# Latent attention's loop: value norm as a quadratic form, low output products a step later, all exps by head

## The chip, the core and the metric

One core of a Trainium2 chip runs the whole program. The metric is the device time of one execution in microseconds (us); every time below comes from the profile, the listed runs or an answer of the trace.

## The reference

The program is a small language-model tower: token embedding, retention, a mixture of experts, multi-head attention, and last a feed-forward layer made of latent attention. Only that last layer is touched. With B = 2 sequences of S = 1024 tokens, G = 8 groups, 16 heads a group, width D = 128, L = 100 latents:

```python
kc = jnp.einsum('bsd,bsl->bld', k, w).reshape(b, L, G, DQK)
vc = jnp.einsum('bsd,bsl->bld', v, w).reshape(b, L, G, DV)
qk = jnp.einsum('bsghd,blgd->bghsl', q, kc) * (1.0 / DQK ** 0.5)
att = jax.nn.softmax(qk, axis=-1)
z = jnp.einsum('bghsl,blgd->bsghd', att, vc).reshape(b, s, G * H * DV)
zn = _l2norm(z, G * H * DV) * wz_g1
h1 = jax.nn.silu(zn @ wz_w1 + wz_b1)
```

The norm of `z` is over all 128 heads of a token. Two more small layers follow.

## The kernel before, in words

`latent` has a setup block (`early`, lines 1371 to 1667) and the loop (`late`, from 1669). A block begins only when every engine has left the one before it.

**Setup.** Token weights are made, then per group the keys `kcT` and values `vcT` (PE line 1516, DVE line 1643). For the norm, values with latents on partitions are made in four 100x512 products (PE 1535), completed on DVE (1657), and split into a high part (ACT 1568) and a low part (DVE 1661) in `vc`. Splitting a number into two rounded parts and adding the products of the parts is how this kernel gets its precision: three products, high x high, high x low, low x high (`PARTS`). The first share (below) is made last (PE 1542, ACT 1571, DVE 1666).

**Loop.** Heads go in "fives" (26 of them a sequence, the last with three heads; QH = 5). For one five, `wk` (wq times the keys) turns scores into one product, and `share` (the values times the gain times w1) turns the output into one product, so `z` itself is needed only for its norm. A step `n` is one head of a five for half a sequence (512 tokens); K = 512 steps, ten for a five. Every engine has its own list of work over `n` from -8 on, written out by hand, and executes it strictly in that order:

- PE, per step: `score` (1 of 4 tiles of 128 tokens x 5 heads, three matmuls of 500 columns into one of two banks of `ps_s`, line 2236), the next five's `wk` and `share` pieces in the bank that is free just then (2243, 2252), `add` (output, six matmuls of 512 columns into `ps_h`, 2286), `turn` (four transposes of the next step's attention into `ps_t`, 2265), `reduce_heads` (z, three matmuls of 512 columns into `ps_z`, 2297). In a full five the fifth head's rows are spread over the other four, so that step has no `add`.
- DVE: `shift` (maximum of a tile, 1899; for two tiles of four also the subtraction, 1906), `total` (sum 1913, reciprocal 1915), `low` (low part of the transposed attention, 1921), the low parts of `wk` and `share` (1934, 1940), `mean_wq` (1926, first sequence only).
- ACT: `exponentials` (whole tile where DVE subtracted, 2089; else by head out of PSUM with the maximum as bias, five instructions, 2097), `copy_last` (2108), `high` (rounded copy of the transposes, 2118), `square` (of z, 2125), high parts of `wk` and `share`.
- POOL: `weight` (attention = exps times reciprocal, 1854), `add_squares` (1867), and products for wq and the values (1829, 1836, 1844).
- SP: loads of the next weights and moves of `share` rows.

`ps_t` and `ps_z` are one bank each: `turn(n+1)` waits until `low(n)` has read, and `reduce_heads(n)` until the square of n-1 has read. Scores have three buffers in SBUF (`sc`, k % 3). While the second sequence runs, the first one's small layers are done in between ("tail", steps given by `MIDDLE`).

## Time and profile before

| | |
|---|---|
| three runs | 2964.38, 2971.10, 2971.51 us; median 2971.1 |
| profiled execution | 2967.45 us |
| its span, first to last instruction | 2965.7 us |
| mean granted TensorE clock | 0.965 of full speed |
| loop, first score to last z | 1269.5 to 2942 us of the span |

In the rows, PE is TensorE's matmuls, PEld its weight loads, DVE VectorE, ACT ScalarE, POOL GpSimd, SP SyncE. A row of a timeline gives start, duration, engine, line, operation, output and inputs, and xN where N instructions in succession are merged: its duration runs from the first one's start to the last one's end. PE's matmuls are pipelined and their ends are modelled.

### The profile page before, as it was taken

Reading aid. Unit: us, or ns where it says so; the run is one execution under the profiler, and the core shown is the slowest. Engines: PE = TensorE matmul, PEld = TensorE weight load, DVE = VectorE, ACT = ScalarE, POOL = GpSimd, SP = SyncE. Lnnn points to the kernel's source line nnn. Section 1 sums busy time; section 2 is a strip of 40 time slices with the busy share of each in tenths; the row PEclk is TensorE's granted clock in tenths of the full one; section 3 lists DMA queues with packets and bytes.
Section 4 is the critical chain, followed back from the end, with each engine's and each line's share of the span. In section 5 each row is a group of like instructions: output and inputs, shape, how many; then the busy total and the mean of one; then the engine's idle time right before and its main releaser. Section 6 shows DMA issues by size and latency. Waiting matters only on the chain.

```text
span 2965.7 us, 45312 instructions
## 1 busy us (share of the span) xinstructions
PE 2757.2 (93%) x14694; PEld 2262.0 (76%) x14726; DVE 2142.6 (72%) x3759; ACT 1855.5 (63%) x4190; POOL 2065.5 (70%) x1502
## 2 busy tenths in 40 slices
PE   4699796979999999689999999999999999999998
PEld 3477565867888888568888888888787887888886
DVE  4699896447666676577777777777677777877765
ACT  2688684436666665256666666666666666666664
POOL 7599694007777777257777777777687777777773
PEclk8799897989999999789999999999999999999998
DMA  2222120000000000101111111011011110111100
GB/s 85 62 82 65 59 62 29 1 29 1 1 1 1 1 1 1 65 34 35 46 36 37 43 36 46 33 36 44 34 35 41 38 35 33 41 45 36 45 22 8
DMA packets 46856, 102.77 MB, mean 35 GB/s; under 512 B 10788, under 2 KB 24892, under 8 KB 45984
## 3 DMA queue, kind: packets, MB, share of 16 engines
q1 hardware_dynamic: 45088, 96.73, 9.8%
q0 software_dynamic: 1536, 3.15, 0.4%
q8 instruction: 121, 1.98, 0.3%
q14 instruction: 111, 0.91, 0.1%
HBM read 80.17 MB, written 1.05 MB: 27 GB/s over the span
## 4 chain that ended last, share of the span: by engine, by line
PE 51%; issue 2%; DVE 2%; POOL 1%; ACT 1%; POOLq 0%; ACTq 0%; DVEq 0%
PE lat_ps_h L2286 18%; PE lat_ps_z L2297 11%; PE lat_ps_s L2236 9%; PE lat_ps_t L2265 7%; PE lat_ps_s L2252 3%; PE lat_ps_s L2243 2%; POOL lat_zz L1867 1%; DVE latm_attT L1921 0%; ACT latm_sc L2097 0%; DVE latm_top L1899 0%; DVE lat_share L1940 0%; PE lat_ps_s L2339 0%; DVE latm_tot L1913 0%; ACT lat_share L2139 0%; POOL latm_att L1854 0%
## 5 line engine op out<-in xcount | busy, mean ns | idle before, releaser
L1854 POOL TENSOR_TENSOR latm_att<-latm_sc,latm_tot 128x500 f32<-128x500 f32 (+1 forms) x416 | 421.5, 1013 | 413.9 <-DVE latm_tot L1915 402.1
L2286 PE MATMUL lat_ps_h<-latm_attT,lat_share 125*128 125x512 f32 (+1 forms) x2472 | 670.4, 406 | 5.4 <-ACT latm_attT L2118 3.1
L1867 POOL TENSOR_TENSOR lat_zz<-lat_zz,lat_zsq 128x512 f32<-128x512 f32 x507 | 657.9, 1298 | 16.8 <-ACT lat_zsq L2125 9.3
L2118 ACT CAST latm_attT<-lat_ps_t 125x512 fp32r<-125x512 f32 (+1 forms) x512 | 302.0, 590 | 500.5 <-PE lat_ps_t L2265 500.5
L2286 PEld LDWEIGHTS lat_ps_h<-latm_attT,lat_share 125*128 125x128 f32 (+1 forms) x2472 | 464.4, 189 | 116.5 <-DVE latm_attT L1921 7.1
L1921 DVE TENSOR_TENSOR latm_attT<-lat_ps_t,latm_attT 125x512 fp32r<-125x512 f32 (+1 forms) x512 | 352.4, 688 | 233.6 <-ACT latm_attT L2118 232.5
L2297 PE MATMUL lat_ps_z<-latm_attT,lat_vc 100*128 100x512 f32 x1536 | 484.8, 424 | 0.0
L1055 POOL TENSOR_SCALAR mha_probs<-mha_probs,mha_inv 128x1024 f32<-128x1024 f32 x128 | 364.7, 2850 | 112.3 <-DVE mha_inv L1276 112.1
L2236 PE MATMUL lat_ps_s<-lat_wk,lat_xr 128*128 128x500 f32 (+1 forms) x1248 | 352.4, 391 | 11.4 <-PEq L97 4.8
L372 POOL TENSOR_TENSOR ret_probs<-ret_probs,ret_shared 128x1024 f32<-128x1024 f32 x128 | 305.7, 2425 | 40.3 <-ACT ret_probs L580 40.3
L2265 PEld LDWEIGHTS lat_ps_t<-ident,latm_att 128*125 128x125 f32 (+1 forms) x2048 | 284.5, 175 | 64.0 <-POOL latm_att L1854 16.7
L2125 ACT ACTIVATE lat_zsq<-lat_ps_z 128x512 f32<-128x512 f32 x512 | 312.1, 609 | 13.3 <-PE lat_ps_z L2297 5.4
L2265 PE MATMUL lat_ps_t<-ident,latm_att 128*125 128x128 f32 (+1 forms) x2048 | 314.9, 276 | 1.8 <-DVE latm_attT L1921 1.7
L1899 DVE TENSOR_REDUCE latm_top<-lat_ps_s 128x5 f32<-128x500 f32 (+1 forms) x416 | 278.1, 669 | 24.1 <-PE lat_ps_s L2236 4.9
L2236 PEld LDWEIGHTS lat_ps_s<-lat_wk,lat_xr 128*128 128x128 f32 x1248 | 236.2, 191 | 69.1 <-issue 7.4
L1913 DVE TENSOR_REDUCE latm_tot<-latm_sc 128x5 f32<-128x500 f32 (+1 forms) x416 | 272.9, 656 | 2.4 <-ACT latm_sc L2089 2.3
L2097 ACT ACTIVATE latm_sc<-lat_ps_s,latm_top 128x100 f32<-128x100 f32 x1024 | 264.9, 359 | 6.8 <-DVE latm_top L1899 6.8
L2297 PEld LDWEIGHTS lat_ps_z<-latm_attT,lat_vc 100*128 100x128 f32 x1536 | 251.7, 190 | 22.3
L1210 ACT CAST mha_probsT<-mha_psT 128x512 fp32r<-128x512 f32 x256 | 138.0, 590 | 155.3 <-PE mha_psT L1123 154.1
L1283 DVE TENSOR_TENSOR mha_probsT<-mha_psT,mha_probsT 128x512 fp32r<-128x512 f32 x256 | 164.7, 685 | 95.7 <-ACT mha_probsT L1210 95.7
L1107 PE MATMUL mha_psS<-mha_keys,mha_xr 128*128 128x512 f32 x768 | 209.1, 407 | 1.2 <-ACT mha_probs L1201 1.2
L1138 PE MATMUL mha_psO<-mha_probsT,mha_v 128*128 128x512 f32 x768 | 201.2, 398 | 0.2 <-issue 0.2
(371 smaller groups left out, 4785.9 us busy)
## 6 DMA issues: line engine op xcount, KB each, us to landing
lat_w_in<-in_w_fives SPq DMA_DIRECT2D x52, 640.0 KB, 4.2
lat_wq_in<-in_wq_fives SPq DMA_DIRECT2D x52, 320.0 KB, 2.9
ret_shared<-in_decay SPq DMA_DIRECT2D x16, 960.0 KB, 5.0
lat_share<-lat_share SPq DMA_DIRECT2D x200, 50.0 KB
ret_qk_head<-ret_qk_parts SPq DMA_DIRECT2D x256, 32.0 KB, 2.0
moe_w<-in_W SPq DMA_DIRECT2D x2, 1024.0 KB, 4.8
ret_xpos<-in_xpos_q SPq DMA_DIRECT2D x1, 1024.0 KB, 5.1
ret_xpos<-in_xpos_k SPq DMA_DIRECT2D x1, 1024.0 KB, 8.5
```

Of the source, the lines that this page charges most:

```text
L372: nc.gpsimd.tensor_tensor(probs[:, k % 4].rearrange("p (j s) -> p j s", j=TB), probs[:, k % 4].rearrange("p (j s) -> p j s", j=TB), decay[ ...
L1055: nc.gpsimd.tensor_scalar(probs[:, step % 4], probs[:, step % 4], inv[:, step % TB:step % TB + 1], None, ALU.mult).then_inc(s["normed"], 1)
L1854: nc.gpsimd.tensor_tensor(att[:, k % SLOTS].rearrange("p (j l) -> p j l", j=QH)[:, 0:n, 0:L], sc[:, u, 0:n * L].rearrange("p (j l) -> p j ...
L1867: nc.gpsimd.tensor_tensor(dst, dst, zsq[:, n % 2], ALU.add).then_inc(s["zz_added"], 1)
L1899: e.tensor_reduce(top[:, k % 2, 0:n], src, AX.X, ALU.max, negate=True).then_inc(s["topped"], 1)
L1921: e.tensor_tensor(attT[0:w, n % 2, 1], ps_t[0:w, :], attT[0:w, n % 2, 0].bitcast(F32), ALU.subtract).then_inc(s["attT_ready"], 1)
L2118: e.copy(attT[0:w, n % 2, 0], ps_t[0:w, :]).then_inc(s["attT_high"], 1)
L2125: e.activation(zsq[:, n % 2], ps_z[:], ACT.Square).then_inc(s["squared"], 1)
L2236: mm = e.matmul(ps_s[:, k % 2, cols], xr[:, x_part, tile * P:(tile + 1) * P], wk[:, q % 2, w_part, cols], start=(i == 0), stop=(i == 2))
L2265: mm = e.transpose(ps_t[0:w, i * P:(i + 1) * P], att[:, (k + i) % SLOTS, j * ROWS:j * ROWS + w], ident[:])
L2286: mm = e.matmul(ps_h[:, f, c, :], share[0:w, q % 2, w_part, cols], attT[0:w, n % 2, a_part], start=(n % NS in (0, QH) and (a_part, w_part) ...
L2297: mm = e.matmul(ps_z[:], vc[:, v_part, group(q, j)], attT[0:L, n % 2, a_part], start=(i == 0), stop=(i == 2))
```

## The change

1. The squared norm of z is computed as a quadratic form in the attention weights. The setup makes, per sequence and group, the 100x100 Gram matrix of the values (`gram`). Half of what rounding leaves over of its diagonal is subtracted along rows and columns (`move_diagonal`); `linear` gives it back, since a row's weights sum to one. `forms` holds the doubled matrix's rounded part and, for the rounded weights, a triangle of it with the low parts. In the loop `reduce_heads` has two matmuls (rounded weights, low part of the weights), and in place of ACT's `square` DVE's `weigh` computes (product + linear) times the rounded weights. The sums over 128 partitions become sums over 100.
2. On PE, `add` is split: the two low products of step n-1 come in iteration n, then the transposes of n+1, then the four high products of n. z of n-1 comes first.
3. All four score tiles of a block go through exps by head from PSUM; one in four (`summing`) also sums on ACT. Sums and copies have their own steps (`totalled_at`, `copied_at`).
4. The parts of `wk` and `share` are split one iteration later on ACT and DVE; a bank goes back when it is next needed (`returned`).

```diff
-                        for b in range(B):
-                            mm = e.matmul(spare[1][0:L, 2 * B * L + b:2 * B * L + b + 1], wsv[0:1, b * L:(b + 1) * L], ones[0:1, 0:1],
-                                          start=True, stop=True)
-                        mm.then_inc(wsl_made, 1)
...
+                def gram(i):
+
+                    for j in range(4):
+                        mm = e.matmul(gram_bank(i)[:, j * L:(j + 1) * L], vcT[:, 4 * i + j], vcT[:, 4 * i + j], start=(j == 0), stop=False,
+                                      skip_group_check=True)
+                    mm.then_inc(gram_made, 1)
+
+                def move_diagonal(nth, i):
+
+                    e.wait_ge(shift_ready, START + nth + 1)
+                    for j in range(4):
+                        dst, low = gram_bank(i)[:, j * L:(j + 1) * L], shifts[:, 4 * i + j]
+                        e.matmul(dst, low, ones[0:L, 0:L], start=False, stop=False, skip_group_check=True)
+                        mm = e.matmul(dst, ones[0:L, 0:L], low, start=False, stop=True, skip_group_check=True)
+                    mm.then_inc(form_made, 1)
...
-                for b in range(B):
-                    for half in range(2):
-                        i = 2 * b + half
-                        if i == 2:
-                            e.wait_ge(wsl_ready, START + 1)
-                        cols = slice((G + 4 * half) * D, (G + 4 * half + 4) * D)
-                        e.matmul(spare[(2, 3, 0, 1)[i]][0:L, :], uv[:, b * L:(b + 1) * L], wkv[:, cols], start=True,
-                                 stop=True).then_inc(vc_made, 1)
+                gram(0)
+                gram(2)
+                e.wait_ge(kv_ready, START + 2 * G)
+                gram(1)
+                gram(3)
...
+                for nth, i in enumerate(GRAMS):
+                    move_diagonal(nth, i)
```
The setup's new work on DVE, ACT and POOL, and the loop:

```diff
+                four = lambda a: a.unsqueeze(1).to_broadcast([L, 4, L])
+                for nth, i in enumerate(GRAMS):
+                    e.wait_ge(halved, START + nth + 1)
+                    nc.gpsimd.tensor_tensor(shifts[:, fours(i)], four(ident[0:L, 0:L]), minus_half[:, fours(i)].unsqueeze(2).to_broadcast([L, 4, L]),
+                                            ALU.mult).then_inc(shift_ready, 1)
+                for nth, i in enumerate(GRAMS):
+                    e.wait_ge(form_high, START + nth + 1)
+                    nc.gpsimd.tensor_tensor(upper[:, fours(i)], forms[:, 1, fours(i)].bitcast(F32), four(halves[:, 0]), ALU.mult).then_inc(upper_ready, 1)
...
-                for b in range(B):
-                    e.wait_ge(vc_ready, START + 2 * b + 2)
-                    e.copy(vc[:, 0, b * G:(b + 1) * G].rearrange("l g d -> l (g d)"), vc_full[:, b]).then_inc(v_high, 1)
...
+                for nth, i in enumerate(GRAMS):
+                    e.wait_ge(form_made, START + nth + 1)
+                    e.activation(forms[:, 1, fours(i)].rearrange("l g m -> l (g m)"), gram_bank(i), ACT.Copy, scale=2.0).then_inc(form_high, 1)
...
                 e.wait_ge(s["wk_high"], START + 1)
                 e.tensor_tensor(wk[:, 0, 1], bank(0)[:, 0:HL], wk[:, 0, 0].bitcast(F32), ALU.subtract).then_inc(s["wk_ready"], 1)
...
+                four = lambda a: a.unsqueeze(1).to_broadcast([L, 4, L])
+                for nth, i in enumerate(GRAMS):
+                    mine = fours(i)
+                    e.wait_ge(gram_made, START + nth + 1)
+                    c.then(e.tensor_tensor(work[:, mine], gram_view(i), four(ident[0:L, 0:L]), ALU.mult))
+                    c.then(e.tensor_reduce(diag_full[:, mine], work[:, mine], AX.X, ALU.add))
+                    c.then(e.tensor_copy(diag_high[:, mine], diag_full[:, mine]))
+                    c.then(e.tensor_tensor(linear[:, mine], diag_full[:, mine], diag_high[:, mine].bitcast(F32), ALU.subtract))
+                    e.tensor_scalar(minus_half[:, mine], linear[:, mine], -0.5, None, ALU.mult).then_inc(halved, 1)
...
                                     ALU.subtract).then_inc(s["share_ready"], 1)
+                for nth, i in enumerate(GRAMS):
+                    mine = fours(i)
+                    e.wait_ge(form_high, START + nth + 1)
+                    c.then(e.scalar_tensor_tensor(work[:, mine], gram_view(i), 2.0, forms[:, 1, mine].bitcast(F32), ALU.mult, ALU.subtract))
+                    c.then(e.tensor_tensor(work[:, mine], work[:, mine], four(halves[:, 1]), ALU.mult))
+                    e.wait_ge(upper_ready, START + nth + 1)
+                    e.tensor_tensor(forms[:, 0, mine], work[:, mine], upper[:, mine], ALU.add)
```
```diff
-            direct = lambda k: k % 4 >= 2
-            summing = lambda k: False
+            direct = lambda k: True
+            summing = lambda k: k % 4 == 2
             shifts_to = lambda k: sum(1 for i in range(k + 1) if not direct(i))
             sums_to = lambda k: sum(1 for i in range(k + 1) if not summing(i))
-            finished = lambda n: [k - 1 for k in scored(n) if k > 0] + [KT - 1] * (n == scored_at[KT - 1] + 1)
+            later = lambda offsets: list(itertools.accumulate(
+                (n + (1 if k >= 4 and heads_in(k - k % 4 - 4) < QH else offsets[k % 4]) for k, n in enumerate(scored_at)), max))
+            totalled_at = later((1, 3, 1, 1))
+            copied_at = list(map(max, totalled_at, later((2, 3, 2, 2))))
+            totalled = lambda n: [k for k in range(KT) if totalled_at[k] == n]
+            copying = lambda n: [k for k in range(KT) if copied_at[k] == n]
...
+                    if not summing(k):
+                        e.tensor_reduce(tot[:, u, 0:n], sc[:, u, 0:n * L].rearrange("p (j l) -> p j l", j=n), AX.X, ALU.add).then_inc(s["summed"], 1)
+                        e.wait_ge(s["summed"], START + sums_to(k))
                     e.reciprocal(tot[:, u, 0:n], tot[:, u, 0:n]).then_inc(s["inv_ready"], 1)
...
+                def weigh(n):
+
+                    q, half, j = steps[n]
+                    mine = group(q, j)
+                    e.wait_ge(s["z_ready"], START + n + 1)
+                    if n >= 2:
+                        e.wait_ge(s["zz_added"], START + n - 1)
+                    e.scalar_tensor_tensor(zsq[0:L, n % 2], ps_z[0:L, :], linear[:, mine:mine + 1], attT[0:L, n % 2, 0].bitcast(F32),
+                                           ALU.add, ALU.mult).then_inc(s["z_weighed"], 1)
...
+                def low_piece(n):
+
+                    if n in wk_at:
+                        low_wk(wk_at[n], spare_bank(n))
+                    if n in share_at:
+                        low_share(*share_at[n], spare_bank(n))
```
```diff
+                for n in range(-LEAD, END + 1):
+                    if 0 <= n < K:
+                        low(n)
+                    if 1 <= n <= K:
+                        weigh(n - 1)
...
+                    if needed_by(n):
+                        low_piece(n - 1)
+                    for k in scored(n):
                         shift(k)
...
+                    for k in totalled(n):
+                        total(k)
+                    if not needed_by(n):
+                        low_piece(n - 1)
...
-                    for k in finished(n)[-1:]:
-                        total(k)
-                    if 0 <= n + 1 < K:
-                        low(n + 1)
...
-
-                def square(n):
-
-                    e.wait_ge(s["z_ready"], START + n + 1)
-                    if n >= 2:
-                        e.wait_ge(s["zz_added"], START + n - 1)
-                    e.activation(zsq[:, n % 2], ps_z[:], ACT.Square).then_inc(s["squared"], 1)
...
+                    if n - 1 in wk_at:
+                        high_wk(wk_at[n - 1], spare_bank(n - 1))
+                    if n - 1 in share_at:
+                        high_share(*share_at[n - 1], spare_bank(n - 1))
                     if 0 <= n + 1 < K:
                         high(n + 1)
-                    for k in scored(n)[:-1]:
+                    for k in scored(n):
                         exponentials(k)
-                        copy_last(k - 1)
-                    for k in scored(n)[-1:]:
-                        exponentials(k)
-                    if 0 <= n < K:
-                        square(n)
-                    for k in finished(n)[-1:]:
+                    for k in copying(n):
                         copy_last(k)
```
```diff
-                    e.wait_ge(s["attT_high"], START + n + 1)
-                    for a_part, w_parts in ((0, (0, 1)), (1, (0,))):
-                        if a_part == 1:
-                            e.wait_ge(s["attT_ready"], START + n + 1)
-                        for f in range(2):
-                            for w_part in w_parts:
-                                cols = slice(j * FF2 + f * P, j * FF2 + (f + 1) * P)
-                                mm = e.matmul(ps_h[:, f, c, :], share[0:w, q % 2, w_part, cols], attT[0:w, n % 2, a_part],
-                                              start=(n % NS in (0, QH) and (a_part, w_part) == (0, 0)),
-                                              stop=(n + 1 == half_done(q // NQ, c) and a_part == 1), skip_group_check=True)
-                    mm.then_inc(s["added"], 1)
+                    e.wait_ge(s["attT_high"] if a_part == 0 else s["attT_ready"], START + n + 1)
+                    for f in range(2):
+                        for w_part in ((0, 1), (0,))[a_part]:
+                            cols = slice(j * FF2 + f * P, j * FF2 + (f + 1) * P)
+                            mm = e.matmul(ps_h[:, f, c, :], share[0:w, q % 2, w_part, cols], attT[0:w, n % 2, a_part],
+                                          start=(n % NS in (0, QH) and (a_part, w_part) == (0, 0)),
+                                          stop=(n + 1 == half_done(q // NQ, c) and a_part == 1), skip_group_check=True)
+                    if a_part == 1:
+                        mm.then_inc(s["added"], 1)
...
-                    e.wait_ge(s["squared"], START + n)
+                    e.wait_ge(s["z_weighed"], START + n)
                     e.wait_ge(s["attT_ready"], START + n + 1)
-                    for i, (v_part, a_part) in enumerate(PARTS):
-                        mm = e.matmul(ps_z[:], vc[:, v_part, group(q, j)], attT[0:L, n % 2, a_part], start=(i == 0), stop=(i == 2))
+                    for part in range(2):
+                        mm = e.matmul(ps_z[0:L, :], forms[:, part, group(q, j)], attT[0:L, n % 2, part], start=(part == 0), stop=(part == 1))
                     mm.then_inc(s["z_ready"], 1)
...
-                    for made in (n - 2, n - 1):
-                        if made >= -LEAD and free_from(made) == n:
-                            free_spare(made)
+                    if 1 <= n <= K:
+                        reduce_heads(n - 1)
+                    for made in returned.get(n, ()):
+                        free_spare(made)
                     for k in scored(n):
                         score(k)
-                    if n in wk_at or n in share_at:
+                    if 1 <= n <= K:
+                        add(n - 1, 1)
+                    if 0 <= n + 1 < K:
+                        turn(n + 1)
+                    if 0 <= n < K:
+                        add(n, 0)
+                    if n in spare_of:
                         free_scores(last_scored(n) - (1 if scored(n) else 0))
...
-                        if any(due(n, stage) for stage in ("norm", "wide", "power", "result")):
-                            free_scores(last_scored(n) - (1 if scored(n) else 0))
                         tail(n)
-                    if 0 <= n < K:
-                        add(n)
-                    if 0 <= n + 1 < K:
-                        turn(n + 1)
-                    if 0 <= n < K:
-                        reduce_heads(n)
```

## Rows read from the trace of the kernel before

**Rows 1.** Page, part 1: busy us (share of the span) and instructions of each engine.
```profile
PE 2757.2 (93%) x14694; PEld 2262.0 (76%) x14726; DVE 2142.6 (72%) x3759; ACT 1855.5 (63%) x4190; POOL 2065.5 (70%) x1502
```
**Rows 2.** Windows: stretch, its length, busy us of each engine, granted clock, DMA share, GB/s.
```profile
1345.64:1377.14 31.50, 31.50 (x164) 26.17 (x163) 24.10 (x45) 21.64 (x57) 24.58 (x24) 1.00 0.11 39
...
2100.00:2600.00 500.00, 493.87 (x2523) 405.85 (x2522) 380.02 (x695) 331.37 (x849) 369.19 (x322) 0.99 0.11 38
```
**Rows 3.** Waits in the loop: who waited for whom, total us, times, longest us.
```profile
ACT latm_attT L2118 <- PE lat_ps_t L2265: 500.5, 409, 4.8
...
DVE latm_attT L1921 <- ACT latm_attT L2118: 232.5, 386, 3.1
...
PEld lat_ps_t L2265 <- POOL latm_att L1854: 16.7, 50, 0.8
```
**Rows 4.** Timeline: one step of the loop.
```profile
1355.58 0.60 PE L2265 MATMUL lat_ps_t<-ident,latm_att 128*125 128x128 f32 x4
...
1355.93 0.94 PE L2297 MATMUL lat_ps_z<-latm_attT,lat_vc 100*128 100x512 f32 x3
...
1356.22 0.59 ACT L2118 CAST latm_attT<-lat_ps_t 125x512 fp32r<-125x512 f32 x1 [0.69 <-PE lat_ps_t L2265]
...
1356.70 1.29 ACT L2097 ACTIVATE latm_sc<-lat_ps_s,latm_top 128x100 f32<-128x100 f32 x5
1356.72 0.85 PE L2236 MATMUL lat_ps_s<-lat_wk,lat_xr 128*128 128x500 f32 x3
1356.84 0.69 DVE L1921 TENSOR_TENSOR latm_attT<-lat_ps_t,latm_attT 125x512 fp32r<-125x512 f32 x1 [0.97 <-ACT latm_attT L2118]
1356.93 1.29 POOL L1867 TENSOR_TENSOR lat_zz<-lat_zz,lat_zsq 128x512 f32<-128x512 f32 x1
...
1357.40 1.56 PE L2286 MATMUL lat_ps_h<-latm_attT,lat_share 125*128 125x512 f32 x6
1357.60 0.68 DVE L1899 TENSOR_REDUCE latm_top<-lat_ps_s 128x5 f32<-128x500 f32 x1
...
1358.91 0.66 DVE L1913 TENSOR_REDUCE latm_tot<-latm_sc 128x5 f32<-128x500 f32 x1
...
1359.61 0.19 DVE L1915 RECIPROCAL latm_tot<-latm_tot 128x5 f32<-128x5 f32 x1
```
**Rows 5.** Groups in the loop: line, tiles, count, then busy us and mean ns.
```profile
L2125 ACT ACTIVATE lat_zsq<-lat_ps_z 128x512 f32<-128x512 f32 x512 | 312.1, 609 | 13.3 <-PE lat_ps_z L2297 5.4 <-POOL lat_zz L1867 0.8
...
L1906 DVE TENSOR_TENSOR latm_sc<-lat_ps_s,latm_top 128x500 f32<-128x500 f32 (+1 forms) x208 | 139.5, 671 | 7.2
...
L2089 ACT ACTIVATE latm_sc<-latm_sc 128x500 f32<-128x500 f32 (+1 forms) x208 | 128.2, 618 | 9.7 <-DVE latm_sc L1906 9.7
...
L1926 DVE TENSOR_REDUCE lat_wq_sum<-lat_wq 128x5 f32<-128x640 f32 x25 | 20.3, 811 | 1.3 <-POOL lat_wq L1829 1.3
```
**Rows 6.** Timeline: the end of the setup, and its accumulating exps.
```profile
1227.10 1.15 ACT L1555 ACTIVATE latw_xp<-latw_wT,latw_st 100x1024 f32<-100x1024 f32 x1
1228.15 0.19 ACT L1555 ACTIVATION_READ_ACCUMULATOR latw_xp<-latw_wT,latw_st 100x1 f32 x1
1228.24 0.95 ACT L1559 ACTIVATE latw_w_tok<-latw_w_tok 128x400 f32<-128x400 f32 x2
...
1230.93 0.57 DVE L1596 TENSOR_TENSOR latw_w_tok<-lat_ps_t,latw_tk 128x400 f32<-128x400 f32 x1
...
1257.88 1.25 PE L1527 MATMUL lat_ps_h<-lat_kcT,lat_wq 128*128 128x100 f32 x10
...
1260.44 0.74 DVE L1657 SCALAR_TENSOR_TENSOR latw_hidT<-latw_bv_row,latw_wsl,lat_ps_t 100x512 f32<-100x512 f32 x1
...
1262.41 2.32 PE L1542 MATMUL lat_ps_h<-lat_w_in,lat_vcg 128*100 128x256 f32 x10
...
1265.61 1.61 DVE L1666 TENSOR_TENSOR lat_share<-lat_ps_h,lat_share 100x512 fp32r<-100x512 f32 x3
...
1269.57 2.84 PE L2236 MATMUL lat_ps_s<-lat_wk,lat_xr 128*128 128x500 f32 x6 [4.84 <-PEq L97]
```

137 lines of the change are left out of this document (64 added, 73 removed).

## Prediction

> **What bounds the kernel now.** I read the page first, then the windows, then waits, then one step of the timeline. The page shows TensorE busy for 93% of 2965.7 us [rows 1]; since matmul ends are modelled, that alone proves little. The windows say where it is full. A "five" (five heads, 10 steps of the latent loop) repeats every 31.50 us, and within it PE has no gap at the full granted clock, while DVE is busy 24.10 us, ACT 21.64 and POOL 24.58 [rows 2]. The list of waits agrees: ACT and DVE wait for PE and for each other, PE for almost nothing (16.7 us in the whole loop) [rows 3]. DVE's 232.5 us wait for ACT's copy is a wait that costs nothing today, but it matters later.
>
> The timeline of one step shows what the 3.22 us consist of, from start to start: transposes 0.35 us, three z matmuls 0.79, three score matmuls 0.68, six output matmuls 1.40 [rows 4]. Six output matmuls end 1.56 us after the first starts, and one takes about 0.396, so they follow each other every (1.56 - 0.396) / 5 = 0.233 us. This spacing, not the listed duration, is what a removed matmul gives back.
>
> **The change, part by part.**
> *Two z matmuls instead of three.* `reduce_heads` runs in 512 steps; 512 x 0.233 = 119.3 us of PE, or 31.50 - 2.33 = 29.17 us per five, if PE stays full. The first z matmul costs more (0.79 less two spacings of 0.233 is 0.32) because it follows the transposes; now the high output products follow them and inherit that extra, so only one plain spacing is saved. The Trainium skill ("TensorE: Matmul & The Clock Gate", Back-to-back issue gap) puts a sustained 512-column matmul at about 131 ns; by it the 512 would give 67 us and the sum below would be about 2920. The row measures this very stream, so 0.233 it is.
>
> *The square moves from ACT to DVE.* The 512 squares leave ACT (0.61 us each [rows 5]) and 512 `weigh` calls, a scalar_tensor_tensor over 100x512 from PSUM, join DVE. The nearest row is one of the same form in the setup: 0.74 us [rows 6]. DVE loses the subtraction of two tiles in four (0.67 us [rows 5]) and the sum of one tile in four (0.66 [rows 4]). Per five: 24.1 - 4 x 0.67 - 2 x 0.66 + 10 x 0.74 = 27.5 us, 94% of 29.17. That is tight, but below.
>
> *All exps by head.* ACT loses ten squares (6.1) and four whole-tile exps (4 x 0.62 [rows 5]) and gains four tiles of five exps (4 x 1.29 [rows 4]). Two tiles per five also accumulate. A read of the accumulator follows its exp, and the next exp starts 0.09 us after the read [rows 6]: 10 x 0.09 at least, 10 x 0.19 (the read's length) at most. ACT: 21.6 - 6.1 - 2.5 + 5.2 + 0.9 = 19.1 us (20.1 at most). The PSUM bank of a score tile is now released after its exps rather than after the subtraction, some 0.6 us later; its next use is two tiles on, at least two steps, which covers it.
>
> *POOL* keeps its work; an add over 100 partitions instead of 128 is taken at the same 1.29 us [rows 4], since no row shows it shorter. 24.6 of 29.2 us.
>
> *The order on PE.* In a step: two z matmuls of the step before (0 to 0.47 us), scores (to 1.15), low products of the step before (to 1.62), transposes of the step after (to 1.97), high products (to 2.99). Two waits could hurt. First, z must not overwrite `ps_z` before `weigh` has read it: its z_ready comes at about 0.63, `weigh` ends near 1.4, and the next z starts at 2.99, so 1.6 us are spare. Second, the next transposes need `low` to have read `ps_t`. Today transposes to end of `low` is 1356.84 + 0.69 - 1355.58 = 1.95 us [rows 4]; if nothing else is in the way, `low` would end 3.57 us into the step, and the next transposes start at 1.62 + 2.99 = 4.61. But `low` stands on DVE's queue behind `weigh`, the maximum, the sum and the reciprocal: 0.66 + 0.74 + 0.68 + 0.70 (the sum until the reciprocal may start [rows 4]) + 0.19 = 2.97, so it ends near 3.7 instead. 0.9 us are spare. Behind `low` wait the transposes, and behind those everything else on PE; that is the step on which the forecast hangs. Steps without scores are shorter on PE (about 2.3 us) but also on DVE (no maximum, no sum).
>
> *Where the cover is thin.* In 25 fives DVE also sums wq (0.81 us and a small one, about 1.0 [rows 5]) in a step that has a low share too. Followed through, `low` then ends about level with the transposes: 0.2 us each, 5 us in all; between 0 and 25. While the first batch's tail runs (2100 to 2600), PE is idle 6.1 us already [rows 2], because of long DVE stretches; with less room I take 5 us more (0 to 20).
>
> *Setup.* Gone are eight value matmuls and their DVE and ACT work; in come 16 Gram products, 12 small DVE steps, POOL products and 32 products that move the diagonal. One full-precision product is two PE instructions, 0.125 us each (ten in 1.25 [rows 6]): the Grams take 4 us from about 1259, the first share 2.3 (its row now), the diagonal 64 x 0.125 = 8 us, to about 1273.3. DVE's diagonals (0.57 for 400 elements [rows 6], twice, and three small ones, 1.8 per quarter) finish at about 1268, ahead of that. Then the last quarter's ACT copy 0.57 and DVE's 0.74 + 0.57 + 0.57: the block ends near 1276. Now it ends at 1267.2, and the loop begins 2.3 us behind [rows 6]. So +9 us. If PE fell to half its clock there, the diagonal would take 8 us more: +17; if the quarters overlap better, +6. The DMA of `halves` replaces that of `bv_row` in the same place on SP, long before use.
>
> *Lead-in and end.* Transposes ahead of wk's products help the first step, later banks hurt: 0, within 3 us.
>
> **Sum.** The profiled execution took 2967.5 us, 1.7 more than its span and 3.6 less than the median of the runs. 2967.5 - 119.3 + 9 + 5 + 5 = 2867, so 2868 us. With the bounds (setup +6 to +17, stalls 0 to 45, ends within 3) this case spans 2851 to 2913.
>
> **Rivals.**
> 1. *PE still leads, but DVE's queue costs it time in each step.* At 94% a queue in fixed order has little room to recover from late scores or late copies. If 0.1 to 0.2 us per step is lost, 51 to 102 us of the gain go: about 2905 to 2960. For it: DVE already spends 0.45 us per step (232.5 / 512) waiting for ACT's copy. Against: 0.9 us spare per step.
> 2. *POOL and the weighing exclude each other.* If `weigh` and POOL's instructions could not run side by side, a five would need 24.6 + 7.4 = 32.0 us, beyond today's 31.5; with setup that is about 3000. If only the adds excluded it (10 x 1.29 of POOL's time, so that about half is met), some 30.5: 2967.5 - 50 + 9 = 2926. Against it: `low`, also with one operand in PSUM and one in SBUF, took 0.69 us with an add on POOL beside it, which took its usual 1.29 [rows 4]. The Trainium skill ("SBUF — State Buffer", two separate sides) states such an exclusive lock between POOL and a DVE instruction with two SBUF inputs; by that rule `weigh`, with one input in PSUM, is free, and the trace agrees for `low`.
> 3. *Slower: DVE's wait for ACT stays.* The place is `low`, first in DVE's step, waiting for ACT's copy of the transposes. If that wait stays at 4.5 us per five in place of being filled, DVE needs 27.5 + 4.5 = 32.0 us, 0.5 more than now: 50 x 0.5 + 9 + 5, about 3006. It decides when DVE's busy time and its waits together pass 31.5, that is, with over 4 us of waiting kept. For it: the copy comes late in DVE's order on every step today. Against: `weigh` stands where that gap is, and the transposes now come before the high products, so that the copy starts earlier relative to the next need.
> 4. *No change:* rival 1 at full size, with 0.25 us lost per step, cancels the gain.
>
> **How the numbers follow.** PE stays the bound: 0.70, 2851 to 2913. Rival 1: 0.18. Rival 2: 0.03 (half of it faster). Rival 3: 0.05. No change: 0.04. A measurement here tells about 0.3% (9 us) from no change. Faster is 0.70 + 0.18 + 0.015, with the last steps between rounded, 0.90; same 0.04; slower 0.06. The range from 2846 to 2920 takes the first case with its bounds and the lighter part of rival 1, about 0.8.
>
> **What would show it.** Right: a five of about 29.2 us with PE without gaps; 1024 z matmuls with spacing 0.233; `weigh` at 0.74 us x 512; DVE's wait for ACT's copy cut to well under half; the loop starting 9 us later. Wrong: PE's weight loads for the transposes waiting for `low` by tens of us in all (rival 1); `weigh` or POOL's adds well above 0.74 and 1.29 (rival 2); DVE's wait still above 200 us and a five of 31 or more (rival 3); a z spacing that gives back other than 0.233 per matmul.

## The result and the profile after

The changed kernel takes 2905.8 us (median of nine runs, 2891.3 to 2910.8) against 2968.3 us of the kernel before in the same comparison: ratio 0.979, interval 0.977 to 0.981, 62 us saved where 99 to 103 were forecast. Its profiled execution took 2898.1 us, with a span of 2896.0; that of before spanned 2965.7, so between the two profiles 69.7 us are gone.

Windows of the changed kernel: a five of the first half (steps 100 to 109), a clean five of the second half (steps 416 to 425), and the stretch with the first sequence's tail.

```profile
core 0: us, PE busy (x) PEld busy (x) DVE busy (x) ACT busy (x) POOL busy (x), PEclk, DMA share, GB/s
1589.45:1618.89 29.44, 29.30 (x154) 23.79 (x153) 26.41 (x48) 20.31 (x73) 24.27 (x22) 1.00 0.12 42
2572.74:2601.71 28.97, 28.97 (x153) 23.84 (x152) 25.83 (x47) 20.27 (x73) 24.16 (x22) 1.00 0.12 42
2100.00:2600.00 500.00, 470.20 (x2428) 380.23 (x2427) 435.42 (x776) 321.46 (x1123) 383.06 (x333) 0.99 0.11 38
```

The second row answers to the 31.50 us of [rows 2]: 28.97, PE without a gap at the full granted clock, DVE at 89%. The first is half a microsecond longer, and PE has a gap of 0.14 us in it. In the third PE idles 29.8 us; before it was 6.1.

The waits of the changed loop (who waited for whom: us in total, times, longest), and its new groups:

```profile
DVE latm_attT L1973 <- ACT latm_attT L2186: 45.4, 119, 2.7
DVE lat_zsq L1982 <- POOL lat_zz L1918: 24.1, 49, 1.5
PEld lat_ps_t L2321 <- DVE latm_attT L1973: 23.4, 32, 3.8
```

```profile
L1982 DVE SCALAR_TENSOR_TENSOR lat_zsq<-lat_ps_z,lat_linear,latm_attT 100x512 f32<-100x512 f32 x510 | 382.0, 749 | 118.1 <-PE lat_ps_z L2351 78.6 <-POOL lat_zz L1918 24.1
L2165 ACT ACTIVATION_READ_ACCUMULATOR latm_sc<-lat_ps_s,latm_top 128x1 f32 x507 | 109.1, 215 | 0.0
L1988 DVE TENSOR_REDUCE lat_wq_sum<-lat_wq 128x5 f32<-128x640 f32 x24 | 19.5, 811 | 0.0
L1990 DVE SCALAR_TENSOR_TENSOR lat_wq_shift<-lat_wq_sum,lat_bq 128x5 f32<-128x5 f32 x24 | 10.4, 432 | 0.8
```

DVE's wait for ACT's copy fell from 232.5 us [rows 3] to 45.4, and `weigh` costs 0.749 us, as forecast. But the transposes now wait for the low part, 23.4 us by the weight loads' row, and the instruction of the last line, 128x5 elements only, takes 0.432 us on average.

To see where time went, the loop is cut at the starts of the transposes of its 512 steps. Each figure is the difference of two such starts in one profile (us):

| kernel | to step 0 | 0-245 | 246-405 | 406-485 | 486-510 | rest of the span | clean five |
|---|---|---|---|---|---|---|---|
| before | 1286.1 | 774.3 | 536.5 | 252.0 | 87.1 | 29.7 | 31.50 |
| after | 1293.0 | 725.1 | 525.6 | 231.9 | 89.9 | 30.4 | 28.99 |
| before, two z | 1283.5 | 725.5 | 516.1 | 235.9 | 87.6 | 29.0 | 29.49 |
| after, third z | 1291.4 | 768.2 | 549.6 | 249.5 | 93.2 | 30.7 | 31.19 |
| after, all sums on ACT | 1295.0 | 732.6 | 528.0 | 236.8 | 89.0 | 31.9 | 29.60 |
| after, no sums on ACT | 1281.9 | 734.8 | 530.6 | 231.9 | 88.3 | 30.6 | 28.99 |
| old norm, three z | 1282.3 | 768.6 | 537.8 | 250.4 | 89.1 | 30.8 | 31.30 |
| old norm, two z | 1282.6 | 725.4 | 521.3 | 232.4 | 86.4 | 31.7 | 29.05 |
| transposes last | 1294.5 | 752.7 | 549.6 | 244.9 | 97.4 | 29.1 | 30.61 |
| Newton on GpSimd | 1296.9 | 724.9 | 511.7 | 232.0 | 90.2 | 30.2 | 29.00 |
| mean earlier | 1294.3 | 741.2 | 529.9 | 231.9 | 89.9 | 30.1 | 28.99 |
| three moves | 1291.6 | 724.2 | 507.1 | 231.9 | 90.1 | 30.0 | 28.98 |
| three moves, old norm, two z | 1283.8 | 718.6 | 502.9 | 232.4 | 86.4 | 31.7 | 29.05 |
| three moves, wq's shift on GpSimd | 1284.4 | 714.6 | 509.9 | 231.9 | 90.0 | 30.2 | 28.99 |

The clean five is the column 406-485 divided by eight; "three moves" are told further down. Had every five of the loop (51.1 of them) gained the clean 2.51 us, 128 us would be gone. Steps 406 to 485, the measure, gained theirs by definition. Against that ideal, steps 0 to 245 lost 12.5 us (774.3 - 725.1 = 49.2 of 61.7), the first sequence's tail, 246 to 405, lost 29.3 (10.9 of 40.2), the last steps 9.1; the setup added 6.9 and the end 0.7: -128.3 + 12.5 + 29.3 + 9.1 + 6.9 + 0.7 = -69.8. That is the whole difference; the experiments ask why the first half and the middle fall short.

### The profile page after: what moved, and what is told of

It is laid out like the page before. It is cut to its first block, busy times and chain, and to the rows that moved or that the text cites. A ratio compares the mean times of both kernels' runs of the same rounds, so it can differ in the third digit from the quotient of the medians.

```text
span 2896.0 us, 45559 instructions
## 1 busy us (share of the span) xinstructions
PE 2648.5 (91%) x14266; PEld 2153.4 (74%) x14298; DVE 2283.2 (79%) x3984; ACT 1784.8 (62%) x5008; POOL 2068.4 (71%) x1510
## 4 chain that ended last, share of the span: by engine, by line
PE 47%; DVE 6%; issue 2%; POOL 0%; ACT 0%; POOLq 0%; DVEq 0%; ACTq 0%
PE lat_ps_h L2339 18%; PE lat_ps_s L2292 8%; PE lat_ps_t L2321 8%; PE lat_ps_z L2351 7%; PE lat_ps_s L2308 4%; PE lat_ps_s L2299 2%; DVE lat_zsq L1982 1%; DVE lat_share L2002 1%; DVE latm_attT L1973 1%; DVE latm_top L1950 1%; DVE lat_wq_sum L1988 1%; DVE latm_inv L2022 0%; PE lat_ps_s L2393 0%; ACT latm_sc L2165 0%; POOL lat_zz L1918 0%
## 5 line engine op out<-in xcount | busy, mean ns | idle before, releaser
L2339 PE MATMUL lat_ps_h<-latm_attT,lat_share 125*128 125x512 f32 (+1 forms) x2472 | 747.2, 411 | 0.0
L1918 POOL TENSOR_TENSOR lat_zz<-lat_zz,lat_zsq 100x512 f32<-100x512 f32 x507 | 657.6, 1297 | 43.0 <-DVE lat_zsq L1982 24.1
L2165 ACT ACTIVATE latm_sc<-lat_ps_s,latm_top 128x100 f32<-128x100 f32 x2048 | 564.8, 356 | 40.4 <-DVE latm_top L1950 40.0
L2339 PEld LDWEIGHTS lat_ps_h<-latm_attT,lat_share 125*128 125x128 f32 (+1 forms) x2472 | 437.5, 190 | 71.9
L1982 DVE SCALAR_TENSOR_TENSOR lat_zsq<-lat_ps_z,lat_linear,latm_attT 100x512 f32<-100x512 f32 x512 | 383.5, 749 | 118.6 <-PE lat_ps_z L2351 79.0
L1973 DVE TENSOR_TENSOR latm_attT<-lat_ps_t,latm_attT 125x512 fp32r<-125x512 f32 (+1 forms) x512 | 349.3, 682 | 51.4 <-ACT latm_attT L2186 45.4
L2351 PE MATMUL lat_ps_z<-latm_attT,lat_forms 100*100 100x512 f32 x1024 | 357.5, 430 | 0.0
L2321 PEld LDWEIGHTS lat_ps_t<-ident,latm_att 128*125 128x125 f32 (+1 forms) x2048 | 286.5, 175 | 84.1 <-DVE latm_attT L1973 23.4
L2292 PEld LDWEIGHTS lat_ps_s<-lat_wk,lat_xr 128*128 128x128 f32 x1248 | 234.5, 191 | 124.9 <-DVE lat_share L2002 30.1
L1965 DVE TENSOR_REDUCE latm_tot<-latm_sc 128x5 f32<-128x500 f32 (+1 forms) x312 | 204.5, 655 | 0.1
L2351 PEld LDWEIGHTS lat_ps_z<-latm_attT,lat_forms 100*100 100x100 f32 x1024 | 166.9, 168 | 50.0 <-issue 1.5
```

The source lines that it names most:

```text
L1918: nc.gpsimd.tensor_tensor(dst, dst, zsq[0:L, n % 2], ALU.add).then_inc(s["zz_added"], 1)
L1973: e.tensor_tensor(attT[0:w, n % 2, 1], ps_t[0:w, :], attT[0:w, n % 2, 0].bitcast(F32), ALU.subtract).then_inc(s["attT_ready"], 1)
L1982: e.scalar_tensor_tensor(zsq[0:L, n % 2], ps_z[0:L, :], linear[:, mine:mine + 1], attT[0:L, n % 2, 0].bitcast(F32), ALU.add, ALU.mult).the ...
L2165: bend = e.activation(sc[:, k % 3, mine], ps_s[:, k % 2, mine], ACT.Exp, bias=top[:, k % 2, j:j + 1], accum_out=tot[:, k % 3, j:j + 1] if ...
L2292: mm = e.matmul(ps_s[:, k % 2, cols], xr[:, x_part, tile * P:(tile + 1) * P], wk[:, q % 2, w_part, cols], start=(i == 0), stop=(i == 2))
L2321: mm = e.transpose(ps_t[0:w, i * P:(i + 1) * P], att[:, (k + i) % SLOTS, j * ROWS:j * ROWS + w], ident[:])
```

## Experiments

Ratios are to the kernel before on the same chip, with a 95% interval.

### What one z matmul is worth

```diff
-for part in range(2):
-    mm = e.matmul(ps_z[0:L, :], forms[:, part, group(q, j)], attT[0:L, n % 2, part], start=(part == 0), stop=(part == 1))
+for i, (part, a_part) in enumerate(((0, 0), (1, 1), (1, 0))):
+    mm = e.matmul(ps_z[0:L, :], forms[:, part, group(q, j)], attT[0:L, n % 2, a_part], start=(i == 0), stop=(i == 2))
```

> The changed kernel with a third product added to the value norm in each of the 512 steps (the high form times the high weights is added a second time, so the norm is another number; nothing else differs). Theory (the clean loop is bound by TensorE at 28.97 us per five): each step grows by one matmul spacing, 0.233 us, five 31.3 us, total 2906 + 119 = about 3025 us (3000 to 3040). Rival (VectorE's queue sets the 28.97, since it also shows almost no gap from one low to the next): TensorE's extra 0.233 us falls into waits for VectorE, total under 2966 us (less than +60).

```diff
-for i, (v_part, a_part) in enumerate(PARTS):
-    mm = e.matmul(ps_z[:], vc[:, v_part, group(q, j)], attT[0:L, n % 2, a_part], start=(i == 0), stop=(i == 2))
+for i, (v_part, a_part) in enumerate(PARTS[:2]):
+    mm = e.matmul(ps_z[:], vc[:, v_part, group(q, j)], attT[0:L, n % 2, a_part], start=(i == 0), stop=(i == 1))
```

> The kernel before with two z matmuls instead of three in each step (the product of the low value latents with the high weights is left out of the norm); squares stay on ScalarE, the order of the steps stays. Theory (removed matmuls pay their spacing where VectorE has room, and the changed kernel lost 30 to 40 us because VectorE has none): 2968 - 119 = about 2849 us (2835 to 2865), five 29.0 to 29.2 in the whole loop, and the steps 256 to 405 lose under 30 us against the clean fives. Rival (the old order of steps would not have given the spacing back, and the new order is what earned the gain): 2905 us or more.

Measured: the third z 2986.0 us (1.008, 1.005 to 1.011); two z in the kernel before 2873.9 us (0.970, 0.967 to 0.973). Windows of a clean five (steps 416 to 425), first of the changed kernel with a third z:

```profile
2640.30:2671.51 31.21, 31.21 (x163) 25.58 (x162) 25.90 (x47) 20.30 (x72) 24.30 (x22) 1.00 0.11 39
```

then of the kernel before with two:

```profile
2554.63:2584.14 29.51, 29.35 (x154) 24.35 (x153) 22.68 (x42) 21.36 (x57) 24.40 (x22) 1.00 0.11 38
```

PE is full in the first, and a clean five grows by 2.20 us, 0.220 per matmul: TensorE sets the clean loop, not DVE's queue, although DVE has little idle time there. Over the whole kernel the third z costs 80 us rather than 119: its spacing is smaller, and part of the loss hides under the longer steps (the first half's 768.2 is 31.2 per five, as the clean one; the middle grows by 24.0 where 16 x 2.20 = 35.2 would be full price).

Both expectations of a total missed. The second run is a surprise: leaving out one z matmul in the *old* kernel saves 91 us, and the changed kernel, with all else it does, only 62. Without the matmul's gain the change would cost time. Something in it loses about 30 us by the medians; between the two profiles of the table it is 18 us (2896.0 against 2877.6), 9.5 of it ahead of the loop, where the forecast had 9, and 9.5 in the middle.

### Is it VectorE's load?

```diff
-summing = lambda k: k % 4 == 2
+summing = lambda k: True
```

> The changed kernel with the sums of the exponentials of all four tiles taken by ScalarE's accumulator (of one tile in four before); VectorE loses six sums of 0.67 us per five, ScalarE gains 30 accumulations of 0.09 to 0.2 us. Theory (TensorE sets the clean five, VectorE's full queue costs 11 us by wq's mean and 28 us in the first sequence's tail): the clean five stays 28.9 to 29.0 us, most of these 39 us come back, 2906 - 30 = about 2876 us (2860 to 2890). Rival A (VectorE sets the clean five too): five under 28.5 us and total under 2850 us. Rival B (ScalarE's copies of the transposes now stand behind longer exps): five above 29.2 us, total 2920 us or more.

```diff
-summing = lambda k: k % 4 == 2
+summing = lambda k: False
```

> The changed kernel with no sum on ScalarE: VectorE sums all four tiles, 2 x 0.66 = 1.3 us more per five. Theory (VectorE's queue has 1 to 2 us left per five, spread over two of ten steps, so that the step that gets the sum runs over): 0.5 to 1.3 us per five, 25 to 65 us more, about 2950 us (2930 to 2975). Rival (VectorE is not near the bound, TensorE alone is): 2915 us or less.

Measured: all sums on ScalarE 2917.0 us (0.984, 0.982 to 0.987), none 2908.9 us (0.983, 0.980 to 0.985). Both theories fell: 4 us less per five on DVE (22.0 instead of 25.8) do not help, and two sums more do not move the clean five (28.99). Taking the load off even hurts. The wait of DVE's low part for ACT's copy in steps 410 to 479, changed kernel first, then with all sums on ACT:

```profile
DVE latm_attT L1973 <- ACT latm_attT L2186: 5.1, 14, 0.7
```

```profile
DVE latm_attT L1973 <- ACT latm_attT L2186: 37.1, 56, 0.8
```

ACT's exps, longer by their accumulators (ACT is busy 23.0 us of a clean five instead of 20.3), stand ahead of the copies in its queue; that they are what makes the copies late is argued. DVE's *busy time* alone is not what the first half and the middle lose by. It is not without weight there: with no sums on ACT the first half takes 9.7 us more than in the changed kernel and the middle 5.0 (table), which the earlier start of the loop in that profile hides.

### The new order and the quadratic form apart

The norm as before (value latents `vc`, squares on ScalarE, old setup) in the new order of the loop (shown against the changed kernel), once with three z matmuls (`Z_PARTS = PARTS`) and once with two (`PARTS[:2]`):

```diff
-for part in range(2):
-    mm = e.matmul(ps_z[0:L, :], forms[:, part, group(q, j)], attT[0:L, n % 2, part], start=(part == 0), stop=(part == 1))
+for i, (v_part, a_part) in enumerate(Z_PARTS):
+    mm = e.matmul(ps_z[:], vc[:, v_part, group(q, j)], attT[0:L, n % 2, a_part], start=(i == 0), stop=(i == len(Z_PARTS) - 1))
...
-weigh(n - 1)
...
+square(n - 1)
 high(n + 1)
```

> The change without its quadratic form: the value norm is made as before (three z matmuls, square on ScalarE, old setup), everything else as in the changed kernel (low products a step later, transposes ahead of the high ones, all exps by head). Theory (order and exps alone are worth little in the clean loop, and what the changed kernel lost came from the weighing on VectorE): clean five 31.1 to 31.3 us as with the third z matmul, tail bursts as small as before, 2965 - 15 = about 2950 us (2935 to 2965). Rival (the new order itself costs, which would explain that the change with three z matmuls ran at 1.008 of before): 2975 us or more.

> As the run without the quadratic form, with two z matmuls (the product of the low value latents with the high weights is left out of the norm). Theory: 2.0 to 2.3 us per five less than with three, clean five 28.9 to 29.1, and VectorE, which has no weighing, hides the tail as before: about 2845 us (2830 to 2862), below the kernel before with two z matmuls (2874). Rival (ScalarE, with squares, all exps and a quarter of the sums, becomes the bound): five 29.5 us or more, 2875 us or more.

Measured: three z 2960.2 us (0.998, 0.997 to 1.000), two 2870.2 us (0.967, 0.965 to 0.969). Order and exps alone are worth next to nothing. With two z the clean five is 29.05, but the middle (521.3) and the first half (725.4) fall short of the ideal nearly as in the changed kernel (by 24.0 and 11.4 us; 29.3 and 12.5 there), though there is no weighing and DVE is busy 19.2 us of 29.1. So the weighing is not the main cause either. The first total lies in its theory's range; the second is in neither its theory's nor its rival's.

Then the place of the transposes by itself, in the changed kernel:

```diff
+if 0 <= n < K:
+    add(n, 0)
 if 0 <= n + 1 < K:
     turn(n + 1)
-if 0 <= n < K:
-    add(n, 0)
```

> The changed kernel with the transposes of the next step behind the high output products again, as before the change. Theory (the cycle transposes, copy, low part, next transposes has the same length of one step either way, and the whole new order was worth nothing with three z matmuls): within 10 us of the changed kernel, 2896 to 2916 us. Rival (with steps of 2.97 us the earlier transposes are what keeps the low part ahead of the next ones): five above 29.4 in the clean half, 2920 us or more.

Measured: 2967.0 us (1.000, 0.999 to 1.002), a clean five of 30.61. The theory fell and the rival holds: without the earlier transposes the whole gain is gone. Waits in steps 410 to 479 of this run:

```profile
DVE latm_attT L1973 <- ACT latm_attT L2186: 26.1, 70, 0.7
PE lat_ps_t L2321 <- ACT latm_att L2176: 5.7, 7, 0.8
PE lat_ps_t L2321 <- POOL latm_att L1905: 2.7, 7, 0.4
```

DVE waits for the copy at the head of every one of the 70 steps (5.1 us in 14 steps above), and once or twice in each five PE waits for the probabilities of the next tiles. That the maximum behind the late low part makes them late is argued from the queue's order, not shown. Without the weighing, the old order and the new one with its exps by head are within 5 us of each other, with three z (2965 and 2960) as with two (2874 and 2870). So the quadratic form, with `weigh` where it stands on DVE, needs the earlier transposes, while the new order is worth next to nothing without it. Other places for `weigh` in the old order were not tried.

### Which instruction is late in the middle

The timeline of the changed kernel at one of the long steps, 277 (4.32 us instead of 2.96):

```profile
2120.54 2.72 POOL L1918 TENSOR_TENSOR lat_zz<-lat_zz,lat_zsq 100x512 f32<-100x512 f32 x2
...
2121.75 0.15 DVE L2020 TENSOR_TENSOR latm_newton<-latm_inv 128x8 f32<-128x8 f32 x1
...
2121.94 0.17 DVE L2021 SCALAR_TENSOR_TENSOR latm_newton<-latm_newton,latm_sums 128x8 f32<-128x8 f32 x1
2122.14 1.15 DVE L2022 SCALAR_TENSOR_TENSOR latm_inv<-latm_newton,latm_inv 128x8 f32<-128x8 f32 x1
...
2123.32 0.68 DVE L1950 TENSOR_REDUCE latm_top<-lat_ps_s 128x5 f32<-128x500 f32 x1
2123.92 0.67 DVE L1996 TENSOR_TENSOR lat_wk<-lat_ps_s,lat_wk 128x500 fp32r<-128x500 f32 x1
...
2124.50 0.68 DVE L1973 TENSOR_TENSOR latm_attT<-lat_ps_t,latm_attT 125x512 fp32r<-125x512 f32 x1
...
2124.64 0.94 PE L2292 MATMUL lat_ps_s<-lat_wk,lat_xr 128*128 128x500 f32 x3 [1.09 <-DVE lat_wk L1996]
```

The three Newton instructions are of one size. Two take 0.15 and 0.17 us. The third takes 1.15, and ends at 2123.29; GpSimd's pair of adds ends at 2120.54 + 2.72 = 2123.26. It seems to have waited for GpSimd. Behind it the maximum, wk's low part and the attention's low part are late, and PE stands idle. If this is the cause, the same steps on GpSimd itself must not show it:

```diff
+def newton_step(which, halves, nth, done):
...
+    p.then(nc.gpsimd.tensor_tensor(tmp, y, y, ALU.mult))
+    p.then(nc.gpsimd.tensor_tensor(tmp, tmp, x, ALU.mult))
+    p.then(nc.gpsimd.tensor_scalar(tmp, tmp, -0.5, 1.5, ALU.mult, ALU.add))
+    p.then(nc.gpsimd.tensor_tensor(y, y, tmp, ALU.mult))
...
-inverse_root(0, halves, step, 1e-24 / (G * GH * D), "norm_inverted")
+if b == 1 or step == 0:
+    inverse_root(0, halves, step, 1e-24 / (G * GH * D), "norm_inverted")
```

> The changed kernel with the nine Newton steps of the first sequence's two roots on GpSimd instead of VectorE. In the changed kernel the third instruction of such a step took 1.15 to 1.18 us instead of 0.16 and ended 0.02 us after GpSimd's add beside it. Theory (a VectorE instruction with SBUF operands alone waits for GpSimd's running one, and VectorE has nothing spare there): the bursts of 1.4 to 2.5 us at steps 277, 282, 287, 317, 322, 327, 387, 392 and 397, 17.6 us together, shrink below 0.4 each, total 2906 - 15 = about 2891 us (2883 to 2899). Rival (those bursts come from late scores or banks, or GpSimd gets late with the weights): 2905 us or more.

Measured: 2883.6 us (0.972, 0.970 to 0.974). The lengthened steps 277, 282, 287, 317, 322, 327, 387, 392 and 397 are all within 0.1 us of a clean step; against that step 313 became 1.4 us longer, and the middle as a whole 13.9 us shorter, while the other stretches of the loop stay within 1 us. (The steps' own half microsecond of DVE time left with them; this run does not separate it from the wait.) In the kernel before, instructions of the same group lasted up to 1.2 us too, but its steps 277, 282, 287, 317, 322, 387 and 392 lost at most 0.4 us: that DVE's 0.45 us wait per step [rows 3] took it up there is argued, not tested. (Its steps 327 and 397 lost 2.5 us, of which this says nothing.)

### The same wait in wq's mean

```diff
-wq_at = {(begins[q - 1] - (9 if q == FIVES - 1 else 7) if q > 1 else 1 - LEAD): q for q in range(1, FIVES)}
-vc_at = {begins[q - 1] + (1 if full(q - 1) and q < FIVES - 1 else -1): q for q in range(1, FIVES)}
+wq_at = {(begins[q - 1] - (9 if q == FIVES - 1 else 8) if q > 1 else 1 - LEAD): q for q in range(1, FIVES)}
+vc_at = {begins[q - 1] + (0 if full(q - 1) and q < FIVES - 1 else -1): q for q in range(1, FIVES)}
```

> The changed kernel with the scaling of wq, its mean on VectorE and the scaling of vc one step earlier in each five (the mean then stands at the end of VectorE's step 4 of ten, behind which 0.8 us are idle in the clean loop, instead of step 5). Theory (the mean overruns VectorE's queue by 0.45 us per five in 24 fives): first half's five 29.0 to 29.1 instead of 29.4, 2906 - 10 = about 2896 us (2889 to 2902). Rival (the overrun only moves to the next step, since the queue is full everywhere): five 29.4, 2906 us.

Measured: 2913.5 us (0.981, 0.980 to 0.983), first half's five 30.17: slower, which neither theory nor rival said. The small instruction behind the sum tells why. Its row (count, ns least/median/most) in the changed kernel, with the mean earlier, and with three moves:

```profile
L1990 DVE SCALAR_TENSOR_TENSOR lat_wq_shift<-lat_wq_sum,lat_bq x25: 164/397/665, 1286.9 to 1992.3; 128x5 f32<-128x5 f32 x25
```

```profile
L1990 DVE SCALAR_TENSOR_TENSOR lat_wq_shift<-lat_wq_sum,lat_bq x25: 165/971/1003, 1288.2 to 2006.2; 128x5 f32<-128x5 f32 x25
```

```profile
L2010 DVE SCALAR_TENSOR_TENSOR lat_wq_shift<-lat_wq_sum,lat_bq x25: 164/165/1343, 1283.2 to 1985.8; 128x5 f32<-128x5 f32 x25
```

Alone it takes 0.165 us. A step earlier it met GpSimd's add (1.30 us) sooner after that had begun: about 0.3 us instead of 0.65 to 0.95, and in both kernels it ends 0.02 to 0.03 us after that add. In the next two runs the scalings stand a step earlier as here, the mean right behind the low part, the Newton steps are on GpSimd, and the first sequence's bias is added by ScalarE; the second run has the old norm with two z:

```diff
 low(n)
+if n - 2 in wq_at and wq_at[n - 2] < NQ:
+    mean_wq(wq_at[n - 2])
...
-last = e.tensor_scalar(hT[:, half, f], hT[:, half, f], b1[:, f:f + 1], None, ALU.add)
...
+last = e.activation(hT[:, half, f], hT[:, half, f], ACT.Identity, bias=b1[:, f:f + 1])
```

> The changed kernel with three moves: the first sequence's Newton steps on GpSimd (2884 us alone); wq's mean a step earlier and right behind the low part of step 4, where VectorE waits about 0.9 us for the z matmuls, instead of at the end of step 5, where it delayed step 6 by 0.32 us and step 7 by 0.12; and the first sequence's bias added by ScalarE instead of VectorE. Theory (each instruction costs what it takes beyond the gap it stands in): the first half's five 29.0 to 29.1 instead of 29.45, about -9 us; the bursts at steps 298 and 368 fall from 3.6 and 3.5 to 2 us or less, -3 us; total about 2872 us (2862 to 2880). Rival (VectorE's queue is full, so that a mean anywhere costs a five of 29.4 or more): 2881 us or more.

> The same three moves in the kernel with the new order, the old form of the norm and two z matmuls (the product of the low value latents with the high weights is left out). It ran at 2870 us, its clean five is 29.05, its first half's 29.5, and its steps 277 to 397 show the same bursts of 1.0 to 1.4 us. Theory: -9 us by the mean, -9 us by the Newton steps, -3 us by the bias: about 2849 us (2838 to 2858). Rival (there VectorE has no weighing, so the mean's 0.45 us per five comes from another engine and stays): 2858 us or more.

Measured: 2880.7 us (0.972, 0.970 to 0.973), a miss at the edge of the rival; and 2857.5 us (0.964, 0.962 to 0.966), at the upper edge of its theory, the fastest of all, which leaves out one product. In the first of them a five of the first half takes 29.0 to 29.1 us or, eight times, 30.2; the instruction takes 0.165 us or, in just these eight fives, 1.34. Only that instruction was then moved:

```diff
+p.then(nc.gpsimd.tensor_scalar(wq_shift[:, q], wq_sum[:], -1.0 / D, None, ALU.mult))
+nc.gpsimd.tensor_tensor(wq_shift[:, q], wq_shift[:, q], bq[:, q, :], ALU.add).then_inc(s["wq_mean"], 1)
...
-e.scalar_tensor_tensor(wq_shift[:, q], wq_sum[:], -1.0 / D, bq[:, q, :],
-                       ALU.mult, ALU.add).then_inc(s["wq_mean"], 1)
```

> As the run with the three moves, and the small instruction behind wq's sum (128x5 elements, all operands in SBUF) goes from VectorE to GpSimd, as a multiplication and an addition. In the run with the three moves it took 0.165 us in 16 of the 24 first fives that have it, and 1.34 us in 8, where it ended 0.02 us after GpSimd's instruction; a five took 29.05 us in the first kind and 30.2 in the second. Theory (the wait for GpSimd's running instruction is the whole difference): no five of the first half above 29.3 us, 2881 - 8 = about 2873 us (2866 to 2879). Rival (the 1.15 us come from what else coincides in those fives, such as late scores or banks): fives of 30.2 us remain, 2880 us or more.

Measured: 2871.0 us (0.968, 0.966 to 0.971), as the theory had it. No five of steps 20 to 240 is above 29.1 us, so the wait was the whole difference between the two kinds of fives. This is the fastest version that computes the whole reference, 1.1% below the changed kernel.

## Why the prediction was right, and where it was off

**PE stays the bound in the clean loop.** Right: no gap on PE, and a third z costs its full spacing. (The 16.7 us that the prediction calls PE's waits in the loop are the largest group of its weight loads alone; the matmuls were idle 15.8 us in all from 1286 to 2942, so the reading holds.) The term was 512 x 0.233 = 119.3; the clean loop gives 128, of which the z matmul is 112 (0.220 each, not 0.233) and the order and the rest of the change 16 (31.50 to 31.19 with three z), which the forecast had at nothing: two errors of opposite sign. In the old order one z matmul gives 0.201 (31.50 to 29.49). The Trainium skill ("TensorE: Matmul & The Clock Gate", Back-to-back issue gap) says about 131 ns for a sustained 512-column matmul; the 0.220 of this stream differs, and the measurement decides.

**`weigh`, DVE, ACT, POOL.** `weigh` 0.749 us (0.74 forecast). A five of the first half, the kind that 27.5 was worked out for, holds 26.4 us of DVE, a clean one 25.8; the sum of single lengths counts overlaps twice (in the timeline above the maximum ends at 2124.00, and the next instruction starts at 2123.92). ACT has 20.3 (19.1, and above the bound of 20.1: an accumulator's read takes 0.215 us, not 0.19), POOL 24.2 (24.6).

**The spare time ahead of the transposes.** `low` has enough in the clean loop, as forecast; rival 3 (DVE's wait stays) is out at 45.4 us. But the forecast gave the order itself no price. Putting the transposes last costs 1.6 us per five and the whole gain: the new place is a condition of the gain.

**wq's mean.** The step "about 1.0, the low part ends about level with the transposes: 5 us" took the small instruction at its length without company. It is 0.43 us on average instead of 0.17, and the first half lost 12.5 us instead of 5. The 0.27 us more, 24 times, are 6.4 us; how the rest divides between this wait and the place of the mean was not separated. With both changed, in the last experiment, 10.5 us came back; what remains lies at the half's edges.

**The first sequence's tail.** This is the step that failed most: 5 us taken (0 to 20), 29.3 measured. I read "DVE has less room" from busy time and missed that the small instructions of the roots wait for GpSimd. Rival 2 had the mechanism and ruled it out for `weigh`, rightly: none of its 512 executions takes more than 0.753 us. It was not tried on the instructions whose operands are all in SBUF. The Trainium skill ("SBUF — State Buffer", Who interferes with whom) states that a DVE instruction with two SBUF inputs contends with a GpSimd instruction that reads SBUF, and that `tensor_reduce` does not; the trace agrees with both: the shift (a scalar_tensor_tensor with two inputs in SBUF) took 0.165 us alone and up to 1.34 beside GpSimd's add, the `tensor_reduce` of wq 0.81 us in all 24 cases beside such an add. Of the 29.3 us, the Newton steps were 13.9; the rest are the steps around the scaling, gate and projection, partly present before (32.5 us over the clean five then, 61.8 after), and were not taken apart. Two hints stand in the runs. The kernel before with two z is 44.3 us over its clean fives there (516.1 - 16 x 29.49), 11.8 more than with three, so shorter steps of any kind bring part of the loss to light. And the bias on ScalarE took the steps 298 and 368 from 3.6 and 3.5 us over a clean step to 2.2 each, but added 0.9 each at 300 and 370.

**Setup and end.** The setup was right: from the exponential of the token weights to the first score it takes 42.5 us before (1227.10 to 1269.57 [rows 6]) and 51.8 after (1227.02 to the row below), so 9.3 us more, against 9; over all profiles it is 41.8 to 42.5 with the old setup and 51.1 to 51.8 with the new.

```profile
1278.81 2.84 PE L2292 MATMUL lat_ps_s<-lat_wk,lat_xr 128*128 128x500 f32 x6 [9.67 <-PEq L98]
```

From the first score to the first transposes 2.3 us are gained (16.5 to 14.2), within the lead-in's 3; both together are the table's 6.9. The last steps lose 9.1 and the end 0.7 where 0 (within 3) was taken, so this term failed too. The kernel before with two z loses 5.5 more there than with three (87.6 - 2.5 x 29.49 against 87.1 - 2.5 x 31.50), so a good half seems to come with shorter steps alone; why steps 498 to 510 lengthen stays open.

**The sum.** Against the forecast's 2867.2 for a profile (2967.5 - 119.3 + 9 + 5 + 5): 9.0 more gained in the clean loop, 7.5 more lost by the mean, 24.3 by the tail, 9.8 at the end, 2.1 less by setup and lead-in: +30.5, and 2898.1 was measured. The losses, 12.5 + 29.3 + 9.8 = 51.6 us, go beyond what the bounds allowed (45 and 3). That the time still lies in the range of the first case is in part luck: the clean loop gave 9 us that were not forecast, and the setup stayed far below its bound of 17. Rival 1's price (0.1 us per step, some 51 us) was met on the whole, and its sign appeared (weight loads of the transposes waiting 23.4 us for the low part), but not as it said: the clean steps lose nothing, the fives of the first half about 0.45 us each, and some thirty steps of the tail and the end take 1 to 5 us more than a clean step.

## What to carry to other kernels

A wait that costs nothing can be cover for something. Before filling it, list what it hides: here small VectorE instructions with SBUF operands alone, which last until GpSimd's running one ends. Count such an instruction not by its length but by GpSimd's beside it, and where a queue is full, give it to GpSimd itself. An operand in PSUM is another way to look at: `weigh` and `low`, which have one, kept 0.75 and 0.69 us beside GpSimd; moving a small instruction's operand there was not tried.

A moved instruction has no price of its own: the same mean cost 0, 0.5 or 1.2 us per five by its place and company, and the early transposes are worth 61 us in the changed kernel, while the new order that has them was worth 5 us with the old norm.

## What was not expected of the hardware

How long the small instruction lasts is set by GpSimd's and not by itself: 0.36 to 0.67 us in the changed kernel, 0.76 to 1.00 with the mean earlier, and with the three moves 0.165 or about 1.34 from one five to the next, where GpSimd's add starts within 0.06 us of it in both cases. Each time that it waited, it ended 0.02 to 0.03 us after GpSimd's add.

Nine profiles with one and the same code up to the loop began it between 1281.9 and 1296.9 us. Most of that arises ahead of this layer: its first work on the token weights starts anywhere between 1193.8 and 1208.3; measured from a mark inside the layer, the setup agrees within 0.7 us.
